# First attention with a ninth value column of ones: nine-column products, and exponentials without accumulator output

## The chip, the cores and the metric

The kernel runs on one core of one Trainium2 chip. The time is the device time of one execution in microseconds (us), the median of the timed runs. TensorE does matmuls and transposes out of SBUF into PSUM, ScalarE activations, VectorE elementwise work and reductions, GpSimd elementwise work in SBUF, and SyncE issues transfers. The engines run their own instruction streams and wait for each other by semaphores.

## What is computed

Two decoder layers act on 4 x 256 rows of 128 numbers. Each layer is a cross attention and a feed-forward network, both added to the rows through a tanh gate. The change touches the cross attention of layer 0. Every row picks 64 of the context's rows by index, with repetition, and attends to them with 16 heads of 8 numbers:

```python
q = (x_q @ W_q.T).reshape(b, nq, H, HD)                 # H = 16, HD = 8
c_sel = (x_kv @ W_kv_down.T)[arange(b)[:, None, None], indices]
kv = (c_sel @ W_kv_up.T).reshape(b, nq, K, 2, H, HD)    # K = 64 picks
k, v = kv[:, :, :, 0], kv[:, :, :, 1]
attn = softmax(einsum('bqhd,bqkhd->bqkh', q, k) * SCALE, axis=2)
out = einsum('bqkh,bqkhd->bqhd', attn, v).reshape(b, nq, d)
return out @ W_out.T
```

Layer 0's network, layer 1's attention (16 heads over all 1601 context rows) and layer 1's network follow.

## The kernel before, in words

The kernel does not gather. In these inputs all indices are below 256, so a head attends to 256 keys, each weighted by how often the row picked it: the logarithm of that count is added to the scores, and a key that was not picked gets a very low number. (A general path for other indices stands behind a branch; it is not taken here.)

The 1024 rows are eight tiles of 128 (two per batch element). For each tile, 16 heads go in eight head pairs (`hp`). The work of one pair:

- TensorE: scores of two heads, 256 keys each (L565, `scores0`), into banks 0 and 1 in turn.
- VectorE: score plus mask and the row maximum in one instruction per head (L1259, `max0`), and the negated maxima (L1265).
- ScalarE: one exponential per head of 256 numbers (L980, `exps0`); its accumulator output gives the sum over the keys, into `sum0`. Such an instruction shows in the trace as an ACTIVATE and a read of the accumulator.
- TensorE: four 128x128 transposes of the probabilities (L579, `turn0`); ScalarE copies them to SBUF (L989, `store0`).
- TensorE: the product of probabilities and values (L592, `out0`). The transposed probabilities are the stationary side, and the values of all 16 heads, 128 columns, stream: of these 128 columns only the head's own eight are used. Two key halves accumulate. A full f32 matmul appears in the trace as two weight loads and two matmuls, so the four matmuls of a pair are eight of each.

After four pairs VectorE takes the half tile's own columns out of PSUM and multiplies them by the reciprocal sums (L1270 and L1279, `norm0`): half 0 in pair 5 of the same tile, half 1 in pair 1 of the next. TensorE then transposes (L602) and projects (L607), and VectorE adds to the rows (L1286).

Beside this, the counts of the next tile are prepared. VectorE marks the picks one by one: 64 comparisons of a row of 256 key numbers with one index each (L1197, `picks`), 11 or 10 in each of the pairs 0 to 5, ahead of the pair's maxima; TensorE adds the marks up with identity matmuls (L522, `count_part`). In pair 6 VectorE reads the counts (L1232, L1233), ScalarE takes the logarithm (L969), and in pair 7 VectorE makes the mask (L1239). GpSimd makes the masked queries of the tile after next (L290, `masked_q`), released by the last scores of a tile. Tile 7, the last, prepares nothing.

The order on each engine is written out by hand (`attend0` of each engine). TensorE in pair `hp`: scores of pair `hp`+1, a part of the counts, transposes of pair `hp`, product of pair `hp`-1. Tiles 0, 1, 2 and 7 are straight code; 3 to 6 are two rounds of a loop. `out0` waits at each half for the normalisation of the half before, since both halves use banks 4 and 5.

The values come from the prologue: two matmul groups (L546), copied from PSUM by ScalarE (L965, `V0`).

Of the kernel before, what the change touches and what calls it, by code (L numbers as in the profile page):

```python
# [25 lines left out]

H0, HD0, PICK, KEYS0 = 16, 8, 64, 256
KT0 = KEYS0 // P
PARTS = [range(0, 11), range(11, 22), range(22, 33), range(33, 44), range(44, 54), range(54, 64)]
NP = len(PARTS)  # L30
SCALE0 = HD0 ** -0.5
# [44 lines left out]
def program(nc, x, ctxT, ctx0, idx, gates, wq4, wk4, select, wdT, wvT, woT, w1, b1, theta, wre, wim,  # L76
            w2, b2, wqkv, wout, bo, gamma, beta, wgT, wupT, wdnT, out):
    with ExitStack() as stack:
# [8 lines left out]
        def eb(name, shape, dt=F32):  # L87
# [32 lines left out]


        K0 = eb("K0", [P, GROUPS, B * KEYS0], F32R)
        V0 = eb("V0", [P, B * KT0, P])
        sel = eb("sel", [P, GH + 2])
        QM = eb("QM", [P, 2, H0, P], F32R)
        iota_i = eb("iota_i", [P, KEYS0], I32)
# [10 lines left out]
        P0T = eb("P0T", [P, 2, 2, KT0, P])  # L137
        mx0 = eb("mx0", [P, H0])
        nb0 = eb("nb0", [P, H0])
        sum0 = eb("sum0", [P, 2, H0])  # L140
        rec0 = eb("rec0", [P, H0])
        O0 = eb("O0", [P, H0, HD0])
        O0T = eb("O0T", [P, P])
# [73 lines left out]
                             "l0_probsT_stored", "l0_out", "l0_recip", "l0_normed", "l0_outT",  # L217
                             "l0_outT_stored", "l0_proj"))

        s_range, s_rrow, s_flag = sem("pick_range"), sem("pick_range_row"), sem("flag_ready")  # L220
        (g_xl, g_go, g_qm, g_ctx, g_ckv, g_ckvs, g_kv, g_kvs, g_oh, g_cnt, g_kl, g_c1, g_nv, g_log,
         g_mask, g_s, g_t, g_best, g_shr, g_p, g_pt, g_pts, g_o, g_step, g_norm, g_ot,
# [229 lines left out]
        @block.gpsimd  # L452
        def _(pool):
            pool.memset(ident[:, :], 0.0).then_inc(s_const0, 1)
            pool.memset(identb[:, :], 0.0).then_inc(s_const0, 1)
            pool.iota(iota_i[:, :], pattern=[[1, KEYS0]], base=0, channel_multiplier=0)\
                .then_inc(s_iota, 1)
            pool.wait_ge(s_const0, 2)
            for m in (ident, identb):
                pool.affine_select(out=m[:, :], in_=m[:, :], compare_op=ALU.not_equal, fill=1.0,  # L460
                                   base=0, pattern=[[-1, P]], channel_multiplier=1)\
                    .then_inc(s_const, 1)
            pool.wait_ge(s_const, 2)
            pool.wait_ge(s_w0, 16 * 5)
            pool.wait_ge(s_prol, 4 * GROUPS)

            masked_q(pool, 0, 0).then_inc(s_qm, 1)
            pool.wait_ge(s_qm, 1)
            masked_q(pool, 1, 1).then_inc(s_qm, 1)
            with pool.Fori(1, NT // 2) as j:  # L470
                for u in range(2):
                    pool.wait_ge(s_s0, 8 * (2 * j + u - 1))
                    pool.wait_ge(s_qm, 2 * j + u)
                    masked_q(pool, 2 * j + u, u).then_inc(s_qm, 1)
            pool.wait_ge(s_xn, 2 * NT)
            pool.memset(KB[HD1:, :, :, :].bitcast(F32), 0.0).then_inc(s_ones, 1)
            pool.wait_ge(s_ones, 1)
            for n in range(8):
                pool.wait_ge(s_red, n + 1)
                if n:  # L480
                    pool.wait_ge(s_dv, n)
                pool.tensor_scalar(ff[:, n % 3, 2, :], ff[:, n % 3, 1, :], PI_DOWN, -PI_DOWN, ALU.min,
                                   ALU.max).then_inc(s_dv, 1)
            pool.wait_ge(s_dv, 8)
            pool.memset(QB[HD1:, :, :, :].bitcast(F32), 0.0).then_inc(s_ones, 1)
            pool.wait_ge(s_ones, 2)
            pool.memset(VH[:, :, :, :, HD1:].bitcast(F32), 1.0).then_inc(s_ones, 1)
            pool.wait_ge(s_ones, 3)
            pool.memset(VL[:, :, :, :, HD1:].bitcast(F32), 0.0).then_inc(s_ones, 1)
            pool.wait_ge(s_ones, 4)  # L490
            pool.memset(KB[HD1:HD1 + 2, :, :, :].bitcast(F32), 1.0).then_inc(s_ones, 1)

            def low_part(i, u, kt):

                n = NK * i + kt
                pool.wait_ge(s_pr, n + 1)
                if not (isinstance(n, int) and n < 2):
                    pool.wait_ge(s_pvl, n - 1)
                m = TK if kt < NK - 1 else LASTK
                c = (u + kt) % 2  # L500
                pool.tensor_tensor(PL[0:m, c, :], PR[0:m, c, :], PH[0:m, c, :].bitcast(F32),  # L501
                                   ALU.subtract).then_inc(s_pl, 1)

            for kt in range(NK):
                low_part(0, 0, kt)
            with pool.Fori(0, IT // 2 - 1) as j:
                for u in (1, 0):
                    for kt in range(NK):
                        low_part(2 * j + 2 - u, u, kt)
            for kt in range(NK):  # L510
                low_part(IT - 1, 1, kt)
# [3 lines left out]
        def _(pe):  # L515
# [67 lines left out]
            def out0(t, b, hp):  # L583

                pe.wait_ge(s_pts, 8 * t + hp + 1)
                half = hp // 4
                if hp % 4 == 0 and not (isinstance(t, int) and t + half == 0):
                    pe.wait_ge(s_on0, 2 * t + half)
                for r in range(2):
                    h = 2 * (hp % 4) + r  # L590
                    for kt in range(KT0):
                        last = pe.matmul(PS[:, 4 + h // 4, (h % 4) * P:(h % 4 + 1) * P],  # L592
                                         P0T[:, hp % 2, r, kt, :], V0[:, bass.ds(b * KT0 + kt, 1), :]
                                         .rearrange("p o n -> p (o n)"),
                                         start=(kt == 0), stop=(kt == KT0 - 1))
                last.then_inc(s_o0, 1)
# [51 lines left out]
            def block(b, t, j, n):  # L648
# [28 lines left out]
                for hp in range(8):  # L677
# [7 lines left out]
                    for r in range(2):  # L685
                        h = 2 * hp + r
                        for kt in range(KT0):
                            last = pe.matmul(PS[:, 2 + h // 4, (h % 4) * P:(h % 4 + 1) * P],
                                             P0T[:, 0, r, kt, :], V0[:, kt, :],
                                             start=(kt == 0), stop=(kt == KT0 - 1))  # L690
                    last.then_inc(g_o, 1)

# [259 lines left out]
        def _(a):  # L952
            a.wait_ge(s_gate, 16)
            a.activation(gate[:, :], graw[:, :], ACT.Tanh).then_inc(s_tanh, 1)
            for n, (what, g, half) in enumerate(JOBS):
                if n == 2:
                    ln_scalar(a, 0)
                if n == 6:
# [2 lines left out]
                a.wait_ge(s_pro, n + 1)  # L961
                cols = slice(512 * half, 512 * half + 512)
                dst = {"c": CKV[:, cols], "k": K0[:, g, cols], "q": Q0[:, g, cols].bitcast(F32R),
                       "v": V0[:, :, :].rearrange("p t n -> p (t n)")[:, cols]}[what]
                a.activation(dst, PS[:, n % 6, :], ACT.Copy).then_inc(s_proe, 1)  # L965

            def log_counts(t):
                a.wait_ge(s_c1, t + 1)
# [2 lines left out]
            def exps0(t, u, hp):  # L971
                n = 8 * t + hp
                a.wait_ge(s_nb, n + 1)
                if not (isinstance(n, int) and n < 2):
                    a.wait_ge(s_pt, n - 1)
                if hp == 0 and not (isinstance(t, int) and t < 2):
                    a.wait_ge(s_rec, 2 * t - 2)
                for r in range(2):
                    h = 2 * hp + r
                    last = a.activation(P0[:, hp % 2, r, :], T0[:, hp % 2, r, :], ACT.Exp,  # L980
                                        bias=nb0[:, h:h + 1], accum_out=sum0[:, u, h:h + 1])
                last.then_inc(s_p0, 1)

            def store0(t, hp):
# [35 lines left out]
            def block(b, t, j, n):  # L1020
# [3 lines left out]
                for half in range(2):  # L1024
                    a.activation(K0[:, 2 * half:2 * half + 2, 0:KEYS0],
                                 PS[:, 2 + half, :].rearrange("p (g k) -> p g k", g=2), ACT.Copy)
                a.activation(V0[:, 0:KT0, :].rearrange("p t n -> p (t n)"), PS[:, 1, 0:KEYS0],
                             ACT.Copy).then_inc(g_kvs, 1)
                a.wait_ge(g_c1, n + 1)
                a.activation(logc[:, :], count1[:, :], ACT.Ln).then_inc(g_log, 1)  # L1030
                a.wait_ge(g_best, n + 1)
# [147 lines left out]
        def _(v):  # L1179
# [86 lines left out]
                                ALU.mult).then_inc(s_nb, 1)  # L1266

            def norm0(t, u, half):
                v.wait_ge(s_p0, 8 * t + 4 * half + 4)
                v.reciprocal(rec0[:, 8 * half:8 * half + 8], sum0[:, u, 8 * half:8 * half + 8])\  # L1270
                    .then_inc(s_rec, 1)
                v.wait_ge(s_rec, 2 * t + half + 1)
                v.wait_ge(s_o0, 8 * t + 4 * half + 4)
                if half == 0 and not (isinstance(t, int) and t == 0):
                    v.wait_ge(s_ot, t)

                own = PS[:, 4:6, :].rearrange("p b n -> p (b n)")
                own = bass.AP(own.tensor, own.offset + 64 * half, [own.ap[0], [P + HD0, 8], [1, HD0]])
                v.tensor_tensor(O0[:, 8 * half:8 * half + 8, :], own,  # L1279
                                rec0[:, 8 * half:8 * half + 8].rearrange("p (h o) -> p h o", o=1)  # L1280
                                .to_broadcast([P, 8, HD0]), ALU.mult).then_inc(s_on0, 1)

# [65 lines left out]
            def block(b, t, j, n):  # L1348
# [43 lines left out]
                v.wait_ge(g_o, 8 * n + 8)  # L1392

                for half in range(2):
                    own = PS[:, 2 + 2 * half:4 + 2 * half, :].rearrange("p b n -> p (b n)")
                    own = bass.AP(own.tensor, own.offset + 64 * half,
                                  [own.ap[0], [P + HD0, 8], [1, HD0]])
                    last = v.tensor_copy(gown[:, 8 * half:8 * half + 8, :], own)
                last.then_inc(g_step, 1)
                done(v.tensor_tensor(gacc[:, :, :], gacc[:, :, :],  # L1400
# [330 lines left out]
```

## Time and profile before

| | |
|---|---|
| median of 3 timed runs | 1337.91 us (1335.98 to 1339.26) |
| span of the profiled execution, first to last instruction | 1334.6 us |
| TensorE matmul, busy | 1139.0 us (85%) |
| VectorE, busy | 1020.1 us (76%) |
| ScalarE, busy | 856.5 us (64%) |
| mean granted TensorE clock | 0.950 |
| first attention's tiles, first maximum to last instruction | 49.84 to 273.29 us |

The page gives the profiled execution's span; the times around it are those of the timed runs. Busy shares are means over stages that have different limits: the largest part of the span is layer 1's attention, which the change does not touch. Granted clock 1.00 is 2.4 GHz, 0.50 is 1.2 GHz.

### The profile page before, as it was taken

The page shows a single profiled execution, that of the slowest core. Times are in us where ns is not written, and L with a number is a line of the kernel's source. Part 1 is how long each engine was busy: PE and PEld are TensorE (multiplying, and loading weights), DVE is VectorE, ACT ScalarE, POOL GpSimd, SP SyncE. Part 2 cuts the span into 40 slices and gives each one's busy share as a digit, 9 for nine tenths or more (in the row PEclk, how much of TensorE's full clock was granted, in tenths as well). Part 3 has the DMA queues.
Part 4 walks back from the last instruction along what each step waited for, and adds up shares of the span by engine and source line. Part 5 has one row for each costly group of instructions (what it writes and reads, how often), then busy time and mean ns, then how long its engine had stood idle before and what let it go on. Part 6 is the DMA issues. An engine that isn't in the chain of part 4 may idle for free.

```text
span 1334.6 us, 25600 instructions
## 1 busy us (share of the span) xinstructions
PE 1139.0 (85%) x7749; PEld 987.4 (74%) x7749; DVE 1020.1 (76%) x2474; ACT 856.5 (64%) x1732; POOL 589.2 (44%) x446
## 2 busy tenths in 40 slices
PE   7787878845699999989999998999999899999986
PEld 3566666723388888878888887888888788888883
DVE  7878878669568788768777876878788678777855
ACT  4344434634267777767777776777777677777762
POOL 0211111025055555545555654555556455555660
PEclk9799989966599999999999999999999999999998
DMA  3000000000111221121112212111221211112200
GB/s 103 1 1 1 1 1 0 1 32 0 41 37 38 53 54 42 31 71 36 37 38 52 57 31 71 36 36 36 51 51 38 71 36 37 37 37 52 51 1 16
DMA packets 30149, 47.26 MB, mean 35 GB/s; under 512 B 5904, under 2 KB 18960, under 8 KB 30096
## 3 DMA queue, kind: packets, MB, share of 16 engines
q1 hardware_dynamic: 30096, 46.65, 14.7%
q8 instruction: 22, 0.36, 0.1%
q14 instruction: 31, 0.25, 0.1%
HBM read 15.14 MB, written 0.52 MB: 12 GB/s over the span
## 4 chain that ended last, share of the span: by engine, by line
PE 40%; DVE 24%; ACT 21%; issue 11%; DMA 2%; DVEq 1%; SPq 1%; ACTq 1%; POOL 0%; POOLq 0%
ACT KA L1096 9%; PE PS L798 7%; PE PS L778 5%; DVE onehot L1197 5%; ACT PH L1124 5%; ACT PR L1125 4%; PE PS L838 4%; PE PS L822 4%; PE PS L823 4%; PE PS L840 4%; PE PS L849 3%; DVE negsplit L1560 3%; DVE T L1259 2%; PE PS L592 2%; ACT P L980 2%
## 5 line engine op out<-in xcount | busy, mean ns | idle before, releaser
L501 POOL TENSOR_TENSOR PL<-PR,PH 123x512 fp32r<-123x512 f32 (+1 forms) x416 | 532.7, 1281 | 435.3 <-ACT PR L1125 345.8
L1124 ACT ACTIVATE PH<-PS 123x512 fp32r<-123x512 f32 (+1 forms) x416 | 248.4, 597 | 159.5 <-PE PS L823 153.2
L1546 DVE TENSOR_REDUCE negpart<-PS 128x1 f32<-128x400 f32 (+1 forms) x512 | 283.7, 572 | 51.9 <-PE PS L798 34.0
L838 PE MATMUL PS<-PH,VH 123*128 123x256 f32 (+1 forms) x832 | 276.5, 343 | 13.9 <-ACT PH L1124 13.9
L1125 ACT ACTIVATE PR<-PS 123x512 f32<-123x512 f32 (+1 forms) x416 | 247.7, 596 | 0.0
L1521 DVE SCALAR_TENSOR_TENSOR KB<-PS,WP,KA 64x400 fp32r<-64x400 f32 (+1 forms) x256 | 162.1, 633 | 98.8 <-ACT KA L1096 97.0
L822 PE MATMUL PS<-QA,KA 128*123 128x256 f32 (+1 forms) x832 | 221.9, 289 | 6.7 <-DVE QB L1567 6.3
L840 PE MATMUL PS<-PH,VL 123*128 123x256 f32 (+1 forms) x832 | 226.1, 282 | 0.0
L823 PE MATMUL PS<-QB,KB 128*123 128x256 f32 (+1 forms) x832 | 215.7, 281 | 0.0
L798 PE MATMUL PS<-KA,QA 128*128 128x400 f32 (+1 forms) x512 | 193.9, 381 | 4.3 <-DVE negpart L1546 2.4
L838 PEld LDWEIGHTS PS<-PH,VH 123*128 123x128 f32 (+1 forms) x832 | 158.2, 190 | 42.5 <-ACT PH L1124 22.2
L840 PEld LDWEIGHTS PS<-PH,VL 123*128 123x128 f32 (+1 forms) x832 | 158.8, 191 | 18.9 <-issue 1.0
L849 PE MATMUL PS<-PL,VH 123*128 123x256 f32 (+1 forms) x832 | 166.8, 282 | 0.9 <-POOL PL L501 0.8
L822 PEld LDWEIGHTS PS<-QA,KA 128*123 128x123 f32 (+1 forms) x832 | 154.4, 186 | 13.5 <-issue 11.2
L1096 ACT ACTIVATE KA<-PS,WP 64x400 fp32r<-64x400 f32 (+1 forms) x256 | 151.8, 593 | 8.4 <-PE PS L763 3.6
L823 PEld LDWEIGHTS PS<-QB,KB 128*123 128x123 f32 (+1 forms) x832 | 154.4, 186 | 0.1
L763 PE MATMUL PS<-CT,WP 128*128 128x400 f32 (+1 forms) x256 | 119.9, 551 | 36.2 <-DVE QA L1510 34.1
L980 ACT ACTIVATE P<-T,nb 128x256 f32<-128x256 f32 x128 | 64.3, 503 | 117.9 <-DVE nb L1265 117.6
L849 PEld LDWEIGHTS PS<-PL,VH 123*128 123x128 f32 (+1 forms) x832 | 127.8, 188 | 1.6 <-POOL PL L501 1.4
L1197 DVE TENSOR_SCALAR onehot<-iota,idxf 128x256 bf16<-128x256 bf16 x512 | 108.8, 287 | 12.6 <-issue 7.6
L778 PE MATMUL PS<-WP,CT 128*123 128x128 f32 (+1 forms) x832 | 114.4, 277 | 2.6 <-DVE KB L1521 2.6
L1108 ACT ACTIVATE VH<-PS 123x512 fp32r<-123x512 f32 (+1 forms) x128 | 67.0, 524 | 74.9 <-PE PS L778 74.9
(151 smaller groups left out, 1579.3 us busy)
## 6 DMA issues: line engine op xcount, KB each, us to landing
KA<-KA SPq DMA_DIRECT2D x64, 200.5 KB, 2.8
KA<-KA SPq DMA_DIRECT2D x64, 200.0 KB, 3.1
WP<-in_wqkv SPq DMA_DIRECT2D x32, 193.0 KB, 2.8
QB<-QA SPq DMA_DIRECT2D x32, 128.0 KB, 3.1
CT<-in_ctxT SPq DMA_DIRECT2D x4, 801.0 KB, 4.4
WO<-in_wout SPq DMA_DIRECT2D x32, 64.5 KB, 1.8
X<-in_x SPq DMA_DIRECT2D x1, 512.0 KB, 4.5
AT<-in_ctx SPq DMA_DIRECT2D x1, 512.0 KB, 5.1
```

The lines of the kernel that those rows point to most:

```text
L501: pool.tensor_tensor(PL[0:m, c, :], PR[0:m, c, :], PH[0:m, c, :].bitcast(F32), ALU.subtract).then_inc(s_pl, 1)
L778: last = pe.matmul(PS[0:m, PJ[g % 2], (kt % 4) * P:(kt % 4 + 1) * P], CT[:, kt * TK:kt * TK + m], WP[:, u, 2 * P:3 * P], start=True, stop= ...
L798: pe.matmul(PS[:, MAXB[n % 2], 0:cols], QA[:, u, h, qt * P:(qt + 1) * P], KA[:, u, h, k0:k0 + cols], start=True, stop=True).then_inc(s_ms, 1)
L822: pe.matmul(o, KA[:, u, h, kt * TK:kt * TK + m], QA[:, u, h, :], start=True, stop=False)
L823: last = pe.matmul(o, KB[:, u, h, kt * TK:kt * TK + m], QB[:, u, h, :], start=False, stop=True)
L838: pe.matmul(o, VH[0:m, u, kt, h, :], p, start=(kt == 0 and h == 0), stop=False, skip_group_check=True)
L840: last = pe.matmul(o, VL[0:m, u, kt, h, :], p, start=False, stop=False, skip_group_check=True)
L849: last = pe.matmul(PS[:, OB[u], h * SQ:(h + 1) * SQ], VH[0:m, u, kt, h, :], PL[0:m, (u + kt) % 2, h * SQ:(h + 1) * SQ], start=False, stop= ...
L1096: last = a.activation(KA[0:HD1, u, h, k0:k0 + n], PS[HD1 * h:HD1 * h + HD1, 7 - c % 2, 0:n], ACT.Identity, bias=WP[HD1 * h:HD1 * h + HD1, ...
L1124: a.activation(PH[0:m, c, :], PS[0:m, 2 + c, :], ACT.Exp, scale=SCALE1).then_inc(s_ph, 1)
L1125: a.activation(PR[0:m, c, :], PS[0:m, 2 + c, :], ACT.Exp, scale=SCALE1).then_inc(s_pr, 1)
L1546: v.tensor_reduce(negpart[:, n % NC, n // NC:n // NC + 1], PS[:, n % 2, 0:cols], AX.X, ALU.max, negate=True)\
```

## The change

The values get a ninth column of ones per head, so a head's product gives its sum of exponentials beside its eight outputs. The product streams the head's nine columns and writes them to `h * 9` of bank 4 (half 0) or bank 5 (half 1). The exponentials lose the accumulator output, and with `sum0` the wait for its reciprocal. `norm0` takes the reciprocal out of PSUM, after the wait for the product; the product's wait for the normalisation is looser by one, as a half now has a bank of its own. GpSimd writes the ones, and the value copies write with a gap. The general path is changed alike (eight columns, its accumulator stays).

```diff
+VW = HD0 + 1
-        V0 = eb("V0", [P, B * KT0, P])
+        V0 = eb("V0", [P, B * KT0, H0, VW])
+            pool.memset(V0[:, :, :, HD0:VW], 1.0).then_inc(s_vones, 1)
@@ out0, TensorE
-                if hp % 4 == 0 and not (isinstance(t, int) and t + half == 0):
-                    pe.wait_ge(s_on0, 2 * t + half)
+                if hp % 4 == 0 and not (isinstance(t, int) and t == 0):
+                    pe.wait_ge(s_on0, 2 * t - 1 + half)
...
-                        last = pe.matmul(PS[:, 4 + h // 4, (h % 4) * P:(h % 4 + 1) * P],
-                                         P0T[:, hp % 2, r, kt, :], V0[:, bass.ds(b * KT0 + kt, 1), :]
+                        last = pe.matmul(PS[:, 4 + half, h * VW:(h + 1) * VW],
+                                         P0T[:, hp % 2, r, kt, :],
+                                         V0[:, bass.ds(b * KT0 + kt, 1), 2 * hp + r, :]
@@ prologue, ScalarE
-                       "v": V0[:, :, :].rearrange("p t n -> p (t n)")[:, cols]}[what]
-                a.activation(dst, PS[:, n % 6, :], ACT.Copy).then_inc(s_proe, 1)
+                       "v": V0[:, 4 * half:4 * half + 4, :, 0:HD0]}[what]
+                ps = PS[:, n % 6, :]
+                if what == "v":
+                    a.wait_ge(s_vones, 1)
+                    ps = ps.rearrange("p (t h e) -> p t h e", h=H0, e=HD0)
+                a.activation(dst, ps, ACT.Copy).then_inc(s_proe, 1)
@@ exps0, ScalarE
-                if hp == 0 and not (isinstance(t, int) and t < 2):
-                    a.wait_ge(s_rec, 2 * t - 2)
...
-                                        bias=nb0[:, h:h + 1], accum_out=sum0[:, u, h:h + 1])
+                                        bias=nb0[:, h:h + 1])
@@ norm0, VectorE
-                v.wait_ge(s_p0, 8 * t + 4 * half + 4)
-                v.reciprocal(rec0[:, 8 * half:8 * half + 8], sum0[:, u, 8 * half:8 * half + 8])\
-                    .then_inc(s_rec, 1)
+                v.wait_ge(s_o0, 8 * t + 4 * half + 4)
+                own = PS[:, 4 + half, 0:8 * VW].rearrange("p (h e) -> p h e", e=VW)
+                v.reciprocal(rec0[:, 8 * half:8 * half + 8].rearrange("p (h o) -> p h o", o=1),
+                             own[:, :, HD0:VW]).then_inc(s_rec, 1)
                 v.wait_ge(s_rec, 2 * t + half + 1)
-                v.wait_ge(s_o0, 8 * t + 4 * half + 4)
...
-                own = PS[:, 4:6, :].rearrange("p b n -> p (b n)")
-                own = bass.AP(own.tensor, own.offset + 64 * half, [own.ap[0], [P + HD0, 8], [1, HD0]])
-                v.tensor_tensor(O0[:, 8 * half:8 * half + 8, :], own,
+                v.tensor_tensor(O0[:, 8 * half:8 * half + 8, :], own[:, :, 0:HD0],
```

## Rows read from the trace of the kernel before

**Rows 1.** The page's first line.

```profile
span 1334.6 us, 25600 instructions
```

**Rows 2.** Busy by stretch: start:end, us, busy of each engine (instructions), clock, DMA.

```profile
105.00:133.07 28.07, 22.83 (x186) 19.49 (x185) 23.78 (x113) 13.11 (x42) 3.60 (x1) 1.00 0.00 1
249.19:273.29 24.10, 17.96 (x136) 15.69 (x136) 9.17 (x48) 15.31 (x47) 0.00 (x0) 1.00 0.00 1
```

**Rows 3.** Timeline of tile 2, VectorE: start, us, engine, line, operation.

```profile
113.22 2.25 DVE L1197 TENSOR_SCALAR onehot<-iota,idxf 128x256 bf16<-128x256 bf16 x11
115.38 0.42 DVE L1259 CUSTOM_DVE_ANT_0 T<-PS,mask 128x256 f32<-128x256 f32 x1
116.19 0.17 DVE L1265 TENSOR_SCALAR nb<-mx 128x2 f32<-128x2 f32 x1
```

**Rows 4.** Waits of VectorE, 49.84 to 273.29: us in total, times, longest.

```profile
DVE mask L1239 <- ACT logc L969: 10.8, 7, 1.6
...
DVE O L1279 <- PE PS L592: 5.9, 5, 2.5
```

**Rows 5.** Groups of ScalarE, 49.84 to 273.29: times | busy us, mean ns.

```profile
L980 ACT ACTIVATION_READ_ACCUMULATOR P<-T,nb 128x1 f32 x128 | 24.1, 188 | 0.0
```

**Rows 6.** Timeline of tile 2, pairs 4 to 6, ScalarE, TensorE and VectorE.

```profile
119.91 0.19 ACT L980 ACTIVATION_READ_ACCUMULATOR P<-T,nb 128x1 f32 x1
120.00 0.49 ACT L980 ACTIVATE P<-T,nb 128x256 f32<-128x256 f32 x1
120.40 0.19 ACT L980 ACTIVATION_READ_ACCUMULATOR P<-T,nb 128x1 f32 x1
...
120.64 0.66 PE L579 MATMUL PS<-ident,P 128*128 128x128 f32 x4
121.12 0.97 PEld L592 LDWEIGHTS PS<-V,P0T 128*128 128x128 f32 x8
...
122.36 1.26 PE L522 MATMUL PS<-onehot,identb 128*128 128x256 bf16 x10
...
123.83 0.42 DVE L1232 TENSOR_SCALAR count<-PS 128x256 f32<-128x256 f32 x1 [1.07 <-PE PS L522]
```

**Rows 7.** Timeline of tile 2, masked queries on GpSimd and the mask on VectorE.

```profile
125.64 3.60 POOL L290 TENSOR_TENSOR QM<-ff,sel 128x2048 fp32r<-128x2048 f32 x1 [23.99 <-PE PS L565]
...
127.11 2.41 DVE L1239 SCALAR_TENSOR_TENSOR mask<-logc,never 128x256 f32<-128x256 f32 x1 [1.64 <-ACT logc L969]
```

**Rows 8.** Timeline of the last tile: turnings of two pairs of the same parity.

```profile
259.75 0.66 PE L579 MATMUL PS<-ident,P 128*128 128x128 f32 x4 [0.41 <-ACT P L980]
...
263.83 0.66 PE L579 MATMUL PS<-ident,P 128*128 128x128 f32 x4 [0.40 <-ACT P L980]
```

**Rows 9.** Timeline of layer 1's attention: key projection, matmuls and weight loads.

```profile
609.89 0.94 PE L763 MATMUL PS<-CT,WP 128*128 128x400 f32 x2 [1.23 <-DVE QA L1510]
...
609.89 0.30 PEld L763 LDWEIGHTS PS<-CT,WP 128*128 128x128 f32 x2 [1.44 <-DVE QA L1510]
```

**Rows 10.** Busy by stretch at tile boundaries; the clock is third from the end.

```profile
129.90:133.30 3.40, 1.70 (x14) 1.61 (x14) 2.87 (x15) 1.58 (x5) 0.00 (x0) 1.00 0.00 0
...
71.90:75.30 3.40, 0.68 (x6) 0.48 (x5) 3.35 (x11) 0.89 (x3) 1.31 (x1) 1.00 0.00 0
75.30:78.70 3.40, 3.14 (x15) 3.05 (x16) 2.19 (x12) 1.83 (x8) 0.00 (x0) 0.50 0.00 0
```

**Rows 11.** Timeline at the start of tile 4: one product's weight loads.

```profile
161.15 1.83 PEld L592 LDWEIGHTS PS<-V,P0T 128*128 128x128 f32 x8
```

**Rows 12.** Timeline, VectorE: first maxima of pairs 0 and 1, tiles 1 and 2.

```profile
76.55 0.42 DVE L1259 CUSTOM_DVE_ANT_0 T<-PS,mask 128x256 f32<-128x256 f32 x1
...
81.38 0.41 DVE L1259 CUSTOM_DVE_ANT_0 T<-PS,mask 128x256 f32<-128x256 f32 x1
...
105.00 0.42 DVE L1259 CUSTOM_DVE_ANT_0 T<-PS,mask 128x256 f32<-128x256 f32 x1
...
109.04 0.41 DVE L1259 CUSTOM_DVE_ANT_0 T<-PS,mask 128x256 f32<-128x256 f32 x1
```

More of the change, by code:

```diff
@@ L139, in program @@
         nb0 = eb("nb0", [P, H0])
-        sum0 = eb("sum0", [P, 2, H0])
         rec0 = eb("rec0", [P, H0])
@@ L218, in program @@
                              "l0_outT_stored", "l0_proj"))
+        s_vones = sem("value_ones")
         s_range, s_rrow, s_flag = sem("pick_range"), sem("pick_range_row"), sem("flag_ready")
@@ L687, in block @@
                         for kt in range(KT0):
-                            last = pe.matmul(PS[:, 2 + h // 4, (h % 4) * P:(h % 4 + 1) * P],
-                                             P0T[:, 0, r, kt, :], V0[:, kt, :],
+                            last = pe.matmul(PS[:, 2 + h // 8, (h % 8) * HD0:(h % 8 + 1) * HD0],
+                                             P0T[:, 0, r, kt, :], V0[:, kt, h, 0:HD0],
                                              start=(kt == 0), stop=(kt == KT0 - 1))
@@ L1026, in block @@
                                  PS[:, 2 + half, :].rearrange("p (g k) -> p g k", g=2), ACT.Copy)
-                a.activation(V0[:, 0:KT0, :].rearrange("p t n -> p (t n)"), PS[:, 1, 0:KEYS0],
-                             ACT.Copy).then_inc(g_kvs, 1)
+                a.activation(V0[:, 0:KT0, :, 0:HD0], PS[:, 1, 0:KEYS0]
+                             .rearrange("p (t h e) -> p t h e", h=H0, e=HD0), ACT.Copy).then_inc(g_kvs, 1)
                 a.wait_ge(g_c1, n + 1)
@@ L1394, in block @@
                 for half in range(2):
-                    own = PS[:, 2 + 2 * half:4 + 2 * half, :].rearrange("p b n -> p (b n)")
-                    own = bass.AP(own.tensor, own.offset + 64 * half,
-                                  [own.ap[0], [P + HD0, 8], [1, HD0]])
+                    own = PS[:, 2 + half, 0:8 * HD0].rearrange("p (h e) -> p h e", e=HD0)
                     last = v.tensor_copy(gown[:, 8 * half:8 * half + 8, :], own)
```

## The prediction, made before the changed kernel was run

> **What bounds the kernel now.** I read the page's first line, then the busy times cut at the first score maximum of each tile, then the waits of VectorE, then the timeline of single head pairs. The execution's span is 1334.6 us [rows 1]; the timed runs have a median of 1337.91, so 3.3 us lie around the span, and I add the change of the span to that median. Everything that the diff touches lies in the first attention, some 223 us (49.84 to 273.29); what follows gets the same instructions.
>
> A middle tile has VectorE busy 23.78 of 28.07 us and TensorE 22.83; the last tile, with no picks to mark, has VectorE at 9.17 of 24.10 [rows 2]. So there are two kinds of stretch. In head pairs 0 to 5 of a tile VectorE runs without a gap: eleven marks 2.25 us, two maxima, the negation; from 113.22 to the end of the negation at 116.36 there is no idle time [rows 3]. There nothing that ScalarE or TensorE saves can be seen. Towards the end of a tile VectorE waits: 10.8 us in seven waits of the mask, 5.9 us in five waits of the normalisation [rows 4]. Those waits and the last tile are all that the change can win from.
>
> **The parts.**
>
> *Exponentials without accumulator output.* 128 reads of 188 ns go [rows 5]; of these only what lies on a waiting chain counts. In pair 4 of tile 2 the first read starts at 119.91, the second exponential runs 0.49 us from 120.00, its read ends at 120.59 [rows 6]. Without reads I let the second start where the first read did: it ends at 120.40, 0.19 us earlier. The least gain is 0.10 (the second keeps its start), the most 0.19; I take 0.19, as the read is plainly serial. Who waits: the turning of this pair starts at 120.64, its product's weight loads at 121.12, then scores, then the last count at 122.36, and VectorE's read of the counts at 123.83 [rows 6]. That chain moves 0.19 earlier. The next tile's masked queries on GpSimd start when the last scores of the tile are done, and the mask, though issued at 127.11, ends 0.28 us behind them (129.52 against 129.24) [rows 7]. So the gains before and after the count don't add up: both feed the same start of GpSimd, which is 0.19 earlier. Once per tile: 7 x 0.19 = 1.3 us. In the last tile two pairs take from 259.75 to 263.83, 4.08 us: turning, product, scores, maximum, negation, exponentials, turning again [rows 8]; one pair of exponentials is in each round: 4 x 0.19 = 0.8 us.
>
> *Nine columns.* One head pair's product is eight load-and-stream steps, 0.97 us for the loads [rows 6]. With a load's own record of 0.19 the loads start 0.11 us apart. Is that the load or the stream? The key projection of the second attention tells: its two loads take 0.30, so they too start 0.11 apart, while its streams, of 400 columns, take far longer [rows 9]. The second load began when the first was done, so a load of 128 f32 columns takes 0.11 us by itself. The load stays, since the turned probabilities are still the stationary side; a stream of 9 columns beside it changes the pace of eight steps by nothing, only the last stream, 0.10 us, goes from the end of a group. No row shows a 9-column stream: the bounds of a group's saving are 0 and 0.8 us (eight steps with neither load nor stream to wait for); I take 0.1, as the nearest row has a load alone. The Trainium skill ("TensorE: Matmul & The Clock Gate", Part 2, LDWEIGHTS) has a load cost its columns over 1.2 GHz, 107 ns here, which the rows bear out; its section "Back-to-back issue gap" would have 1 to 64 columns leave about 25 ns a step, and a group would cost some 0.2 us. The two can't both hold here.
>
> *The normalisation.* The reciprocal now reads the product's ninth column, so it stands behind the wait for the product instead of in front of it: I price it at the 0.24 us that it and its hand-over take now, between 0 (where VectorE comes later than the product) and 0.3. At the five waits [rows 4] the product is 0.19 + 0.10 earlier, so the two cancel to -0.05 each, -0.3 us in all. Behind it on VectorE are the next maxima, which is why it is not free.
>
> *At nothing:* the ones column (one short clear on GpSimd before the identity matrices, which TensorE needs only after six matmul groups of the prologue; +0.2 if that cover went), the strided value evictions (VectorE marks picks meanwhile), the looser wait on the output bank (its normalisation is done before the product asks), the dropped wait on the reciprocal. The general-path edits don't run.
>
> Sum so far: -1.3 - 0.8 - 0.3 = -2.4 us.
>
> *The clock.* This is what speaks against the change. TensorE's granted clock has two levels, 2.4 and 1.2 GHz. At the start of tile 1 it fell to the lower one: from 71.90 to 75.30 TensorE had been busy 0.68 of 3.40 us, and the next 3.4 us are at 0.50 [rows 10]. This happens at four of the seven tile boundaries. At the other three it held: at one of them TensorE was busy 1.70 us of such a stretch [rows 10], much of it the very products whose streams now shrink to a fourteenth. In the changed kernel the stretches at all boundaries, and the whole last tile, have far fewer columns streamed; what is left in the product is loads. Whether loads alone keep the clock up the trace cannot show, since in it each load has a stream at least as long behind it. I take it that they don't. Then the clock falls at all seven boundaries, and comes back later, as the work that it meets there is thinner too.
>
> The price: at the lower clock the eight loads of a product take 1.83 us [rows 11], so loads too run at half speed. Between the first two maxima of a tile lie 81.38 - 76.55 = 4.83 us where the clock fell, 109.04 - 105.00 = 4.04 where it held [rows 12]: 0.8 us for a fall that was over before the last product of the tile. If that product runs at the lower clock as well, it adds 0.86 (1.83 - 0.97), and the turning, scores and counts ahead of it some 1 us that the wait for the exponentials only partly covers: up to 2.0. I take 1.5 x 7 = 10.5, less what the four falls cost now, between 0 and 0.8 each, 1.6: +8.9. In the last tile a round of two pairs has 28 such steps (sixteen of products, eight of turnings, four of scores): at 0.11 us some 3.1 us, hidden in the 4.08; at half speed 6.2, which then is the round: +2.1, four times 8.4. Since the fall may come late or be lifted I take two thirds, +5.6.
>
> Sum: -2.4 + 8.9 + 5.6 = +12.1; 1337.9 + 12.1 = 1350.0.
>
> The Trainium skill (the same page, Part 1) calls the low clock the default, lifted by activity. By that rule alone the change costs time wherever TensorE has work left to do on a waiting chain; how much, no row says.
>
> **The rivals.**
>
> *The clock stays as it is*, because loads count as work: only the -2.4 us are left, 1335.5. For it: TensorE's weight loads go on as before. Against it: the falls of before all come where TensorE had little to stream [rows 10], and there will be more such places.
>
> *The product gets really faster* (the side of a gain): the 0.11 us between steps is not a load but the stream, the load of rows 9 being held by something else. A group then loses up to 0.8 us. It decides from the point where a group takes less than 0.6: then the last tile's round gives 4 x 0.8 = 3.2 us, and the chain to the count perhaps 0.4 in each of seven tiles, 2.8; 1337.9 - 2.4 - 6.0 = 1329.5. Against it: the two load rows.
>
> *Nothing is won*: the second exponential keeps its start, and the reciprocal behind the product takes the rest back: 7 x 0.1 + 0.4 of gain against 5 x 0.24 + 0.2 of new wait, +0.3; 1338.2.
>
> **The numbers.** Forecast 0.50; clock unchanged 0.34; product faster 0.08; nothing won 0.06; the rest 0.02. What a measurement of this kernel can tell from no change is about 0.3%, 4 us: 1333.9 to 1341.9. Faster: 0.08 and a small part of the second case, 0.13. Same: most of the second, the fourth, and a forecast that is over-priced, 0.37. Slower: 0.50. The forecast's own range is 1339 (0.8 a boundary, nothing in the last tile) to 1364 (2.0 a boundary, 8.4 in the last tile, together 1356, and 8 more if the lower clock reaches into the marked pairs: there TensorE has 25 steps, 2.8 us, at half speed 5.5 against VectorE's 3.1). The range goes down to 1333 to take in the unchanged clock.
>
> **What would show it.** The lower clock at every tile boundary and through most of the last tile, with its rounds near 6 us: right. Rounds of 3.9 us and the falls where they are now: the first rival. Eight loads in 0.97 us at the full clock confirm the load's price; in under 0.6 they refute it. The accumulator rows gone and the exponentials 0.42 apart confirm the first term. I am wrong if the marked pairs take less than their VectorE work, or if the lower clock is no more frequent than before.

## The result and the profile after

The changed kernel takes 1352.16 us (median of four runs, 1352.01 to 1354.02); the kernel before, beside it, 1337.81. The medians differ by 14.3 us; the ratio of the runs is 1.012, with a 95% interval of 1.0099 to 1.0142, which is 13 to 19 us. The forecast was 1350.0.

The first line of the page after answers to [rows 1]:

```profile
span 1352.2 us, 25573 instructions
```

The profiled execution is the slowest of the four, and its span is 17.6 us longer than that of before; 1.9 of these are its distance to the median (1354.02 against 1352.16). By its marks the 17.6 come about as follows. The first maximum of the last tile is 11.9 us late (261.10 against 249.19, where the second line of [rows 2] starts). The last addition to the rows, with which the tile's work on VectorE ends, is 20.5 us late (292.54 against 272.05), so the last tile adds 8.6. The 2.9 us that come back behind it lie in the second attention and what follows, which the change does not touch and whose length from the last addition on differs by as much among the kernels profiled here (1059.4 to 1062.6 us, 1075.5 in one).

Busy time by stretch of the kernel after (start:end, us, busy of each engine with its instructions, clock third from the end), first a middle tile and the last tile to its last addition, which answer to [rows 2] (there the last tile's line ends 1.2 us behind that addition), then a tile boundary, which answers to [rows 10]:

```profile
106.79:137.80 31.01, 27.00 (x183) 23.48 (x183) 24.08 (x113) 11.58 (x26) 3.60 (x1) 0.78 0.00 1
261.10:292.54 31.44, 29.36 (x136) 28.39 (x134) 9.08 (x47) 12.33 (x28) 0.00 (x0) 0.50 0.00 1
...
99.40:102.80 3.40, 2.20 (x16) 1.61 (x14) 1.92 (x4) 1.69 (x4) 2.95 (x1) 1.00 0.02 5
102.80:106.20 3.40, 0.62 (x4) 0.59 (x4) 3.36 (x14) 1.39 (x3) 0.65 (x1) 0.50 0.00 0
106.20:109.60 3.40, 3.40 (x18) 3.06 (x17) 2.23 (x13) 1.39 (x3) 0.00 (x0) 0.50 0.00 0
109.60:113.00 3.40, 3.40 (x18) 3.03 (x17) 1.76 (x9) 0.00 (x0) 0.00 (x0) 0.50 0.00 0
113.00:116.40 3.40, 3.40 (x18) 2.69 (x17) 3.32 (x18) 1.39 (x3) 0.00 (x0) 0.50 0.00 0
116.45:119.85 3.40, 3.40 (x34) 3.24 (x32) 2.46 (x14) 1.56 (x4) 0.00 (x0) 1.00 0.00 0
```

In the first line the clock's mean over the tile is 0.78 where it was 1.00, and the tile takes 31.01 us instead of 28.07. In the boundary's lines the clock falls to the lower of its two levels at 102.80 and stays there for four stretches, 13.7 us. In the second to fourth of them TensorE has no idle time in the records (3.40 of 3.40) and gets through 18 matmuls a stretch; in the first at the upper level it does 34. Falls like this one stand at all seven boundaries: 13.7 us at five, 17.1 at one, and at the last, from 259.8 on, one that lasts through the whole last tile, with TensorE busy 29.36 of its 31.44 us. Before, four of seven fell, for 3.4 to 6.8 us.

VectorE at the start of that tile (start, us, engine, line, operation, idle time before it and what ended that) answers to [rows 12]:

```profile
106.79 0.42 DVE L1264 CUSTOM_DVE_ANT_0 T<-PS,mask 128x256 f32<-128x256 f32 x1
...
108.90 2.25 DVE L1202 TENSOR_SCALAR onehot<-iota,idxf 128x256 bf16<-128x256 bf16 x11 [1.14 <-PE PS L567]
112.78 0.21 DVE L1276 RECIPROCAL rec<-PS 128x8 f32<-128x8 f32 x1 [1.63 <-PE PS L594]
...
113.17 0.41 DVE L1264 CUSTOM_DVE_ANT_0 T<-PS,mask 128x256 f32<-128x256 f32 x1
```

From 106.79 to 113.17 are 6.38 us, where there were 4.04: VectorE waits 1.14 us for scores and 1.63 for the product. Over the seven boundaries this first interval sums to 40.2 us, before to 30.5: +9.7. The interval from pair 2 to pair 3 is longer too, 3.84 to 4.24 in tiles 1 to 6 where it was 3.26 to 3.41: +4.1 in all.

The waits of VectorE (us in total, times, longest) over the first attention of the kernel after; the second line answers to the first of [rows 4], and the first to its second, since the reciprocal now stands where the product is waited for:

```profile
DVE rec L1276 <- PE PS L594: 19.2, 9, 5.5
DVE mask L1244 <- ACT logc L976: 9.5, 7, 1.4
DVE onehot L1202 <- PE PS L567: 9.0, 14, 1.1
DVE T L1264 <- PE PS L567: 8.9, 5, 3.5
DVE count L1237 <- PE PS L524: 5.4, 7, 0.9
```

The wait for the product has grown from 5.9 to 19.2 us, and the last three lines are all waits for TensorE. Only the mask's wait is shorter, by 1.3 us.

TensorE's weight loads of one product, first in tile 2 at the upper level, then in the last tile at the lower, with what stands around them (answers to [rows 6, 8, 11]):

```profile
125.90 0.97 PEld L594 LDWEIGHTS PS<-V,P0T 128*128 128x128 f32 x8
...
277.61 1.05 PE L581 MATMUL PS<-ident,P 128*128 128x128 f32 x4
278.24 1.83 PEld L594 LDWEIGHTS PS<-V,P0T 128*128 128x128 f32 x8
278.45 1.72 PE L594 MATMUL PS<-V,P0T 128*128 128x9 f32 x8
280.21 0.21 DVE L1276 RECIPROCAL rec<-PS 128x8 f32<-128x8 f32 x1 [1.38 <-PE PS L594]
280.59 1.06 PE L581 MATMUL PS<-ident,P 128*128 128x128 f32 x4
283.58 0.63 PE L581 MATMUL PS<-ident,P 128*128 128x128 f32 x2
```

Eight loads with nine-column streams take 0.97 us, as with 128 columns [rows 6], and 1.83 at the lower level [rows 11]. The turnings at 277.61 and 283.58 are of the same parity: a round of two pairs takes 5.97 us instead of 4.08. At the upper level the group's loads start 0.11 us apart, at the lower 0.21. Of the two rules of the Trainium skill ("TensorE: Matmul & The Clock Gate", Part 2) that the prediction weighs, the one on LDWEIGHTS, 107 ns for such a load, agrees with the first number and not with the second. The 25 ns a step of the Trainium skill's section "Back-to-back issue gap" is given for matmuls without a load each, so the 0.2 us that the prediction made of it does not apply to this group, which costs 0.97.

ScalarE in tile 2 has no accumulator row left:

```profile
127.35 0.91 ACT L985 ACTIVATE P<-T,nb 128x256 f32<-128x256 f32 x2 [1.50 <-DVE nb L1270]
```

Two exponentials take 0.91 us together and start 0.41 apart, near the 0.42 of the prediction's sign. Before, from the first's start at 119.49 to the end of the second's read at 120.59 [rows 6], they took 1.10 us.

### The profile page after: what moved, and what is told of

It reads as the page before. It is cut to its first block, busy times and chain, and to the rows that moved or that the text cites. A ratio compares the mean times of both kernels' runs of the same rounds, so it can differ in the third digit from the quotient of the medians.

```text
span 1352.2 us, 25573 instructions
## 1 busy us (share of the span) xinstructions
PE 1172.7 (87%) x7749; PEld 1020.1 (75%) x7749; DVE 1022.5 (76%) x2474; ACT 843.8 (62%) x1604; POOL 590.2 (44%) x447
## 4 chain that ended last, share of the span: by engine, by line
PE 52%; DVE 23%; ACT 12%; issue 10%; DMA 2%; DVEq 1%; POOL 0%; ACTq 0%; SPq 0%; POOLq 0%
PE PS L801 7%; PE PS L841 5%; ACT KA L1101 5%; PE PS L825 5%; PE PS L781 4%; PE PS L843 4%; PE PS L766 4%; PE PS L826 4%; PE PS L852 4%; PE PS L594 3%; PE PS L524 3%; DVE onehot L1202 3%; DVE negsplit L1561 3%; ACT PR L1130 3%; ACT PH L1129 2%
## 5 line engine op out<-in xcount | busy, mean ns | idle before, releaser
L825 PEld LDWEIGHTS PS<-QA,KA 128*123 128x123 f32 (+1 forms) x832 | 154.8, 186 | 13.5 <-issue 11.2
L985 ACT ACTIVATE P<-T,nb 128x256 f32<-128x256 f32 x128 | 58.0, 500 | 146.6 <-DVE nb L1270 146.6
L291 POOL TENSOR_TENSOR QM<-ff,sel 128x2048 fp32r<-128x2048 f32 x8 | 29.0, 3626 | 198.8 <-PE PS L567 161.6
```

The lines of the kernel that those rows point to most:

```text
L825: pe.matmul(o, KA[:, u, h, kt * TK:kt * TK + m], QA[:, u, h, :], start=True, stop=False)
```

## The experiments

The theory: the exponentials gain a little, and the narrow streams take the upper clock away at the boundaries and in the last tile. The rivals: the time comes from the reciprocal's new place and the output's new layout ("order theory" in the expectations); or TensorE is slower for a reason that has nothing to do with the clock. Runs on other chips had another kernel-before beside them (1335.2 to 1336.7 us), so results are compared by their ratios to it, or by the distance of the medians from it; 0.001 is 1.3 us. The mean clock is that of the profiled run.

| kernel | us | ratio (95%) | mean clock | what it is |
|---|---|---|---|---|
| after | 1352.2 | 1.0120 (1.0099 to 1.0142) | 0.909 | the change |
| exp_only | 1330.9 | 0.9966 (0.9953 to 0.9979) | 0.946 | no accumulators, sums left at one, old product |
| narrow_only | 1354.2 | 1.0146 (1.0124 to 1.0168) | 0.912 | accumulators, product of eight columns |
| wide126 | 1332.4 | 0.9973 (0.9960 to 0.9986) | 0.943 | the change, streams of 126 columns |
| wide72 | 1336.5 | 1.0002 (0.9989 to 1.0014) | 0.937 | the change, streams of 72 columns |
| last_narrow | 1338.6 | 1.0013 (1.0001 to 1.0025) | 0.936 | 126 columns, 9 in the last tile |
| filler | 1358.4 | 1.0178 (1.0155 to 1.0200) | 0.933 | the change, matmuls added inside pairs |
| after_idlefill | 1342.9 | 1.0044 (1.0030 to 1.0059) | 0.929 | the change, matmuls added at boundaries |
| wide_idlefill | 1330.3 | 0.9959 (0.9943 to 0.9975) | 0.953 | wide126 with the same |
| before_idlefill | 1335.4 | 1.0001 (0.9990 to 1.0011) | 0.951 | the kernel before with the same |
| exp_idlefill | 1329.5 | 0.9954 (0.9939 to 0.9970) | 0.947 | exp_only with the same |

**The exponentials alone (exp_only).** On the kernel before:

```diff
+            pool.memset(sum0[:, :, :], 1.0).then_inc(s_sum1, 1)
...
-                                        bias=nb0[:, h:h + 1], accum_out=sum0[:, u, h:h + 1])
+                                        bias=nb0[:, h:h + 1])
```

> The kernel before, but the exponentials give no accumulator output; the sums stand at one throughout, so the softmax of the first attention is left undivided and the output is not the reference's. Clock theory (the narrow streams let TensorE's clock fall, the rest of the change is a small gain): the predicted first two terms alone, 7 x 0.19 + 0.8, so 2.1 us less, 1335.7, clock falls at four tile boundaries as before. Order theory (the loss comes from the reciprocal that now stands behind the product): the same here.

Measured 0.9966, 4.5 us faster (5.0 by the medians): more than the 2.1 that my terms give, although the clock fell at six of the seven boundaries here, twice at one of them (for 3.4 to 6.8 us each). The term was too small.

**The narrow product alone (narrow_only).** On the kernel before, with the sums, the reciprocal and the exponentials as they were:

```diff
-                        last = pe.matmul(PS[:, 4 + h // 4, (h % 4) * P:(h % 4 + 1) * P],
-                                         P0T[:, hp % 2, r, kt, :], V0[:, bass.ds(b * KT0 + kt, 1), :]
+                        last = pe.matmul(PS[:, 4 + half, h * HD0:(h + 1) * HD0],
+                                         P0T[:, hp % 2, r, kt, :],
+                                         V0[:, bass.ds(b * KT0 + kt, 1),
+                                            (2 * hp + r) * HD0:(2 * hp + r + 1) * HD0]
```

> The kernel before with the product alone changed: it streams the head's eight columns; accumulators, sums and the reciprocal ahead of the wait stay. Clock theory: the whole loss and without the exponentials' gain, 1337.8 + 14.4 + 2 = 1354, the lower clock for some 14 us at every tile boundary and through the last tile. Order theory: no loss, 1337 to 1338.

Measured 1.0146, 18 to 20 us slower, without the ones column and with the reciprocal in its old place. So the loss is there with the narrow product alone, and the rival of the reciprocal's place is out. This edit also moves the product's output to one bank a half; wide72 and after_idlefill below separate that from the width of the streams.

**The change with wide streams (wide126, wide72).** The product streams 126 (or 72) neighbouring value columns and the normalisation reads the head's own nine; everything else is the change:

```diff
-                        last = pe.matmul(PS[:, 4 + half, h * VW:(h + 1) * VW],
+                        o, cols = PS[:, 4 + h // 4, (h % 4) * P:(h % 4) * P + 126], slice(first, first + 126)
+                        last = pe.matmul(o, P0T[:, hp % 2, r, kt, :], row[:, cols],
...
+                    own = bass.AP(own.tensor, own.offset + 54 * half, [own.ap[0], [P + VW, 8], [1, VW]])
```

> The changed kernel, but the product streams 126 of the 144 value columns (14 heads with their ones, the own head among them), in two banks a half with the wait of before; normalisation as changed. Clock theory: the loads set the pace, so the streams cost nothing, the clock falls at four boundaries as before and the exponentials' gain is left: 1335.5 (1334 to 1337). Order theory: the loss stays, 1352.

> The changed kernel, but the product streams 72 columns, the half's own eight heads with their ones. Clock theory: between the changed kernel and the one with 126 columns, as the streams are a little over half as long: clock low for 7 to 10 us at boundaries, the last tile mostly at the upper level; 1334 to 1344. If only the pace of the loads mattered (or the order): 1352 as with nine.

Measured 0.9973 with 126 columns, 1.0002 with 72, against 1.0120 with nine: the fewer columns, the slower, at the same number of loads. Between 126 and 72 the output's banks are the same, so that difference is the columns' alone. From 60 us to the last addition the clock is low for 31 us with 126 columns, 55 with 72 and 118 with nine (17 in the kernel before). The last tile of wide126 and its tile 2, by stretch:

```profile
249.66:271.93 22.27, 18.03 (x136) 15.68 (x136) 8.89 (x47) 12.87 (x29) 0.00 (x0) 1.00 0.00 1
...
103.80:131.37 27.57, 23.39 (x175) 20.10 (x174) 21.96 (x103) 10.82 (x25) 3.60 (x1) 0.91 0.00 1
```

The last tile has the same 136 matmuls as the kernel after. There the loads took 28.39 us at the lower level; here they take 15.68 at the upper, in 22.27 us from the first maximum to the last addition (31.44 there). The loads are the same in both kernels; what differs is the columns behind them, the place of the output, and the clock.

**Nine columns in the last tile only (last_narrow).**

```diff
-                wide = True
+                wide = not (isinstance(t, int) and t == NT - 1)
```

> The 126-column kernel with nine columns in the last tile alone. Clock theory: the last tile's part of the loss by itself, 8.6 us in the trace of the changed kernel (some of it from a lower clock that had begun before the tile): 1332.4 + 6 to 9 = 1338 to 1341, boundaries as with 126 columns. Order theory: 1332.4.

Measured 1.0013, that is 0.0040 or 5.3 us above wide126. Its last tile, and one stretch inside it:

```profile
247.96:277.39 29.43, 26.01 (x136) 24.79 (x136) 9.06 (x47) 12.84 (x29) 0.00 (x0) 0.63 0.00 1
...
262.00:265.40 3.40, 3.40 (x17) 3.40 (x17) 1.25 (x7) 1.51 (x4) 0.00 (x0) 0.50 0.00 0
```

The tile starts at the upper level, falls at 255.7, and then has loads in 3.40 of 3.40 us and stays low. The rest of the change's loss, 1.0120 - 1.0013 = 0.0107 or 14.3 us (12.5 by the medians), then belongs to the boundaries.

**Matmuls added inside the pairs (filler).** If only the streams are missed, streams that nobody reads should bring the clock back:

```diff
+                    for _ in range(FILL if r == 0 else 0):
+                        pe.matmul(PS[:, 4 + half, 256:256 + KEYS0], identb[:, :], iota[:, :],
+                                  start=True, stop=True)
```

> The changed kernel with its nine-column products, and after the first head of each pair six more bf16 matmuls of 256 columns that nobody reads (0.64 us of added TensorE work a pair, 41 us in all). Clock theory: the clock holds at most boundaries and in the last tile, and the kernel gets faster although TensorE has more to do: 1338 to 1344. Any theory in which the narrow product costs by its work, its banks or its order: 1352 or more, by up to 10 us.

Measured 1.0178, slower still: a miss. The clock did react, to 0.933 in the mean, with 6.8 us low at a boundary (10.2 at one) instead of 13.7. But the six matmuls of each pair stand between its products, on the path. At the lower level (start, us, engine, line, operation, count):

```profile
114.40 0.86 PE L597 MATMUL PS<-V,P0T 128*128 128x9 f32 x4
115.11 1.24 PE L603 MATMUL PS<-iota,identb 128*128 128x256 bf16 x6
116.19 0.51 PE L597 MATMUL PS<-V,P0T 128*128 128x9 f32 x4
```

They take 1.24 us there. In this tile the intervals from pair 2 to pair 6 became 3.2 to 3.6 us long (2.9 to 3.3 before), and TensorE's records fill them at the upper level too (9.70 of 9.70 us from 119.80 on), so it sets their pace. So the run's time decides nothing between the theories.

**Matmuls added where TensorE has nothing to do (after_idlefill).** At the last pair of each tile, behind its scores, while VectorE and GpSimd make the next mask and masked queries:

```diff
+                        pe.wait_ge(s_nv, t + 2)
+                        for _ in range(IDLE):
+                            pe.matmul(PS[:, 6, KEYS0:2 * KEYS0], identb[:, :], iota[:, :],
+                                      start=True, stop=True)
```

> The changed kernel with twenty bf16 matmuls of 256 columns that nobody reads, put on TensorE at each of the seven tile boundaries where it waits some 3 us for the mask, into the free half of the counts' bank: work that no engine waits for. Clock theory: the clock holds at the boundaries, the first stretch of each tile falls from 5.8 to 6.4 us to about 4.1, so some 11 us come back; the last tile stays slow: 1341 (1338 to 1345). Any theory without the clock: no gain, 1352 to 1355.

Measured 1.0044, as expected within its range: 140 matmuls more than the kernel after, and 8 to 10 us faster. By stretch, tile 2, a boundary and the last tile (its line ends 1.2 us ahead of the last addition):

```profile
104.10:131.75 27.65, 25.76 (x206) 22.11 (x204) 23.87 (x114) 11.57 (x26) 3.60 (x1) 0.94 0.00 1
127.20:130.60 3.40, 3.40 (x20) 2.45 (x19) 2.87 (x12) 1.39 (x3) 0.71 (x1) 0.54 0.00 0
130.60:134.00 3.40, 3.40 (x29) 2.92 (x27) 3.04 (x17) 1.25 (x3) 0.00 (x0) 0.95 0.02 5
249.32:281.77 32.45, 30.13 (x154) 28.49 (x152) 9.07 (x47) 12.02 (x26) 0.00 (x0) 0.55 0.00 1
```

The tile takes 27.65 us with the change's own narrow product, where the change took 31.01 and the kernel before 28.07. The product's output lies where the change put it, so neither its new layout nor its work costs time in this tile. The clock is low for one stretch, while the added streams run, and then up. It still falls at every boundary, for 3.4 us at three, 6.8 at three and 13.7 in two pieces at one; so not all of the loss there comes back. At the last boundary the added matmuls stand on the path: GpSimd has no masked queries to make there, VectorE's mask takes 0.43 us (in the kernel before, at 247.16) instead of 2.41 [rows 7], and the first interval grows from 4.99 to 7.26 us. From its second maximum to its last addition the last tile, which has no idle place for added work inside it, is as long as after the change, 26.44 us against 26.45. So most of the loss at the boundaries is shown to be the clock's.

**The same in the other kernels (before_idlefill, exp_idlefill, wide_idlefill).**

> The kernel before with the twenty idle matmuls at each tile boundary. Clock theory: the four falls at its boundaries go, 2 to 3 us, and the exponentials' gain is not in it: 1333 to 1335. If the gain of the 126-column kernel with idle matmuls came from the clock alone: 1330 to 1331, as that one.

> The kernel whose exponentials alone lost the accumulator output (sums at one, the output is not the reference's), with the twenty idle matmuls. With the clock held, its distance to the kernel before with idle matmuls is the exponentials' gain: predicted 2.1 us, in the traces so far nearer 3.5 (0.45 in a middle tile); its distance to the 126-column kernel with idle matmuls is the price of the reciprocal behind the product: 0 (predicted -0.3 to +0.3). So 1330 to 1331.

> The 126-column kernel with the same twenty idle matmuls at each boundary. Clock theory: the falls that are left at the seven boundaries go too, 4 to 5 us: 1328 (1326 to 1331). Without the clock: 1332.4 or more.

Measured 1.0001, 0.9954 and 0.9959. In all three the clock holds at six of the seven boundaries, so they show the other two terms with the clock out of the way. The kernel before gains nothing in sum, where 2 to 3 us were expected: the first intervals of tiles 1, 4 and 6 are shorter (4.83 to 4.04 us in tile 1), but in the last tile, where no idle time hides the added matmuls, it is 4.77 us, 4.21 before; and the one fall that is left, at tile 5, comes 4.5 us later than before and reaches further into the tile (first interval 5.20, 4.59 before; from pair 2 to pair 3 4.10, 3.34 before). Tile 2 from first maximum to first maximum, in before_idlefill:

```profile
104.76:132.82 28.06, 25.02 (x206) 21.36 (x205) 23.79 (x113) 13.05 (x42) 3.60 (x1) 1.00 0.00 1
```

in exp_idlefill:

```profile
103.55:131.00 27.45, 24.80 (x206) 21.40 (x204) 23.81 (x114) 11.59 (x26) 3.60 (x1) 1.00 0.00 1
```

and in wide_idlefill:

```profile
102.81:130.43 27.62, 24.77 (x206) 21.39 (x204) 23.90 (x114) 11.58 (x26) 3.60 (x1) 1.00 0.00 1
```

Without accumulators the tile loses 0.61 us, three times the 0.19 that I had; the change's order of reciprocal and product gives 0.17 back. Over the kernel, on one chip, the exponentials save 1335.43 - 1329.53 = 5.9 us (6.3 by the ratios); the ones column with the reciprocal behind the product costs 0.0005 or 0.7 by the ratios and -0.7 by the distances of the medians, which is not separated from zero. (exp_only is 1.5 us faster than wide126 on the same chip, and their intervals overlap too.) wide_idlefill and exp_idlefill beat both kernels; between them nothing is decided, and exp_idlefill leaves out the division by the sums, so it is a probe and not a kernel to use.

## Why the prediction was right, and where its terms were off

The direction, the place and the mechanism were as written: a lower clock at every boundary and through the whole last tile, with rounds there of 5.97 us where I wrote 6.2. The 3.3 us that I put around the span mix two executions (around the profiled one of the kernel after lie 1.8: 1354.02 against 1352.2); they do not enter the sum. Two terms of opposite sign, the exponentials and the clock at the boundaries, were too small, and hid each other in the sum; that the sum came within 2.2 us is in part luck:

| term | predicted | measured | from |
|---|---|---|---|
| exponentials | -2.1 | -5.9 to -6.3 | exp_idlefill against before_idlefill |
| reciprocal behind the product | -0.3 | -0.7 to +0.7 | wide_idlefill against exp_idlefill |
| clock, last tile | +5.6 | +5.3 to 5.4 | last_narrow against wide126 |
| clock, boundaries | +8.9 | +12.5 to 14.3 | after against last_narrow |
| sum | +12.1 | +11.2 (medians), +14.0 (ratios) | as a whole +14.3 to 16.0 |

The measured numbers are by the distances of the medians and by the ratios. By the intervals of the ratios each of the four is uncertain by 2.4 to 3.4 us, and the second and third compare runs of two chips. The rows do not add up exactly: the upper two were measured with the clock held, the lower two over wide126, whose clock falls for longer than that of before.

**Exponentials.** The step that failed is "there nothing that ScalarE or TensorE saves can be seen". I had read the pair from its marks on [rows 3], and missed the gap ahead of them: the marks of a pair wait for the scores of that same pair, which come after the turning and the product of an earlier one. Two rows of the kernel before, not among those I chose, show it, the scores of pair 3 and the negation of pair 2:

```profile
112.70 0.48 PE L565 MATMUL PS<-K,QM 128*128 128x256 f32 x2
...
112.92 0.17 DVE L1265 TENSOR_SCALAR nb<-mx 128x2 f32<-128x2 f32 x1
```

The negation ends at 113.09, the scores at 113.18, and the marks start at 113.22 [rows 3]: 0.13 us of waiting, right behind the scores. In the waits of VectorE the same pair of lines has 4.0 us in seven longer waits, which I had not used either. In exp_idlefill the interval from pair 2 to pair 3 of this tile fell from 3.26 to 3.08, which is the read's 0.19. The interval from pair 0 to pair 1 fell from 4.05 to 3.85 likewise, those from pair 4 to pair 7 by 0.06 to 0.12 each. So a tile has the 0.19 about three times, not once.

**The normalisation.** Sign and size over the kernel are too uncertain to call: predicted -0.3, measured -0.7 to +0.7. In tile 2 the first interval is 4.04 in before_idlefill, 3.85 without accumulators and 4.03 with the reciprocal behind the product as well. So the earlier product saves 0.19 there and the reciprocal gives 0.18 back, near the 0.24 that I had priced it at: the two cancel about as written. The table counts the 0.19 with the exponentials, where my sum had taken it into this term, so the row compares unlike things.

**Nine columns.** Confirmed: the eight loads take 0.97 us in the kernel after as before. That the product gets really faster is out.

**The clock at the boundaries.** The first interval after each boundary was sized well: +9.7 us by the traces, +8.9 predicted. What I had left to the range is the next pair. The clock is low for 13.7 us, not only until the first products are done, and the pairs that it reaches into are then bound by TensorE: +4.1 us for the interval from pair 2 to pair 3. Together 13.8, within the 12.5 to 14.3 of the timed runs.

**The clock in the last tile.** I took two thirds of its price because the fall may come late. In last_narrow it did come late (255.7, some 8 us into the tile), and the price is 5.3. In the trace of the change it was low from the start, and from the tile's second maximum to its last addition there are 26.45 us where there were 18.65: +7.8, near the full 8.4. The timed runs of these kernels give sums, not this split, so between 5.3 and 7.8 the share of the last tile in the change itself stays open, and with it what remains for the boundaries.

**Whether loads keep the clock up.** The prediction said that no trace showed it and took it that they don't. In the kernel after, the stretch ahead of the fall (99.40:102.80) has 14 loads in 1.61 us and TensorE's records in 2.20; in the kernel before, a stretch with the same 14 loads in 1.61 and records in 1.70 kept the upper level (the first line of [rows 10]). And the stretch of last_narrow with loads in 3.40 of 3.40 us stays at the lower level. So loads alone neither held the clock here nor lifted it there. The Trainium skill ("TensorE: Matmul & The Clock Gate", Part 1) has activity lift the lower clock; in the last tile after the change, TensorE's records fill 29.36 of 31.44 us and it was not lifted, so the busy share in the profile does not tell by itself which level is granted.

**The first rival**, an unchanged clock, gave 1335.5. That is 2.4 us below the kernel before. wide126, the change with the clock nearer to before, is 3.5 to 3.6 us below the kernel before beside it: the exponentials give more than I had, and its longer falls take a part of that back.

## What to carry to other kernels

Before shortening a matmul's moving side, look whether its steps go at the pace of the loads: if so, a shorter stream saves nothing, and its columns may be what holds TensorE's clock in the stretches where little else streams. Where a boundary costs the clock, matmuls that nobody reads, placed in TensorE's own idle time, can bring it back; on the path they cost more than they return. And read the gap in front of a busy stretch, not only the stretch: an engine that looks full may start each pair at a wait.

## What was not expected

How long the lower clock lasts: behind a fall TensorE needs nearly twice the time for the same loads, its records fill the stretches, and the clock still stays low, 13.7 us at most boundaries and 33 us from 259.8 to the end of the last tile. I had expected it to come back once TensorE had a queue of work. Twenty added matmuls at each of seven boundaries (the group takes 2.36 us at the upper level in wide_idlefill and 4.02 in after_idlefill, where the clock had fallen) made a kernel 8 to 10 us faster:

```profile
127.22 4.02 PE L626 MATMUL PS<-iota,identb 128*128 128x256 bf16 x20
```

The kernel before, whose clock was low for much less time, gained nothing in sum from the same matmuls. Here they paid only where much of the clock was lost.
